# Unread multiplications ahead of a cross-attention kernel's first matmuls and in three gaps near its end

**Profiler page.** One profiled execution on the slowest core, in us unless ns is written; L12 is line 12 of the kernel. 1 busy time (PEld: TensorE's weight loads), 2 busy tenths in 40 slices (PEclk: granted clock), 3 DMA queues, 4 the chain that ended last, 5 costly groups with the idle time before them and its releaser, 6 DMA issues.

```text
span 1385.0 us, 58994 instructions
## 1 busy us (share of the span) xinstructions
PE 1362.3 (98%) x25464; PEld 1054.5 (76%) x25464; DVE 1064.5 (77%) x2257; ACT 1002.8 (72%) x2207; POOL 735.5 (53%) x852
## 2 busy tenths in 40 slices
PE   8999999999999999999999999999999999999996
PEld 6778777777777777777787777777777777777875
DVE  3478777977778877779777779777788777787876
ACT  3577777777777677777677777777776777767885
POOL 5345456555456554466554565454565544655643
PEclk9999999999999999999999999999999999999998
DMA  5010010110000010100100100101010011010000
GB/s 149 18 30 17 18 26 24 27 27 23 27 18 27 27 26 24 28 17 27 27 23 27 27 18 27 27 23 27 18 27 27 23 27 32 12 40 19 7 23 13
DMA packets 46004, 37.03 MB, mean 27 GB/s; under 512 B 17073, under 2 KB 41521, under 8 KB 45745
## 3 DMA queue, kind: packets, MB, share of 16 engines
q1 hardware_dynamic: 44576, 32.89, 8.8%
q10 hardware_dynamic: 1168, 0.36, 0.1%
HBM read 16.42 MB, written 4.19 MB: 15 GB/s over the span
## 4 chain that ended last, share of the span: by engine, by line
PE 96%; ACT 2%; DVE 1%; issue 1%; DMA 0%; POOL 0%; POOLq 0%
PE psum L940 18%; PE psum L928 17%; PE psum L995 10%; PE psum L1013 8%; PE psum L955 8%; PE psum L977 7%; PE psum L1041 7%; PE psum L1005 5%; PE psum L966 5%; PE psum L1049 4%; PE psum L1018 3%; PE psum L947 2%; PE psum L1024 2%; ACT E L1127 1%; ACT E L1122 0%
## 5 line engine op out<-in xcount | busy, mean ns | idle before, releaser
L887 POOL TENSOR_TENSOR E<-E,st 128x512 f32<-128x512 f32 x488 | 497.1, 1043 | 168.3 <-DVE st L1223 157.1
L1122 ACT ACTIVATE E<-E,inv 128x512 f32<-128x512 f32 x384 | 273.4, 722 | 137.3 <-DVE E L1215 135.9
L1211 DVE TENSOR_REDUCE st<-psum 128x8 f32<-128x512 f32 x372 | 240.3, 673 | 148.3 <-PE psum L977 148.0
L1220 DVE TENSOR_REDUCE st<-E 128x8 f32<-128x512 f32 x488 | 321.1, 665 | 34.8 <-ACT E L1115 27.8
L1127 ACT COPY E<-psum 128x512 f32<-128x512 f32 x512 | 275.1, 610 | 35.5 <-PE psum L995 35.4
L940 PE MATMUL psum<-wv,cT 128*128 128x374 f32 (+1 forms) x768 | 273.3, 486 | 0.0
L1215 DVE TENSOR_TENSOR E<-psum,st 128x512 f32<-128x512 f32 x372 | 248.2, 677 | 0.3
L928 PE MATMUL psum<-cT,wk 128*128 128x256 f32 x1024 | 242.4, 385 | 4.8 <-DMA wk<-in_L_xattn_Wk 4.7
L899 POOL TENSOR_TENSOR nt<-nt,powers 128x2 f32<-128x2 f32 (+1 forms) x102 | 19.8, 194 | 424.2 <-DVE nt L1250 402.7
L928 PEld LDWEIGHTS psum<-cT,wk 128*128 128x128 f32 x1024 | 193.0, 191 | 39.5 <-DMA cT<-in_ctx_t 4.7
L940 PEld LDWEIGHTS psum<-wv,cT 128*128 128x128 f32 x768 | 138.1, 189 | 73.2 <-ACT V L1083 8.5
(11 more groups left out here) (63 smaller groups left out, 1613.5 us busy)
## 6 DMA issues: line engine op xcount, KB each, us to landing
KB<-K SPq DMA_DIRECT2D x1536, 8.0 KB
cT<-in_ctx_t SPq DMA_DIRECT2D x32, 256.0 KB, 2.8
xq<-in_x_t SPq DMA_DIRECT2D x32, 128.0 KB, 2.2
out<-xT SPq DMA_DIRECT2D x30, 128.0 KB, 1.8
wk<-in_L_xattn_Wk SPq DMA_DIRECT2D x3, 256.0 KB, 6.0
wv<-in_L_xattn_Wv SPq DMA_DIRECT2D x2, 374.0 KB, 8.7
wq<-in_L_xattn_Wq SPq DMA_DIRECT2D x1, 512.0 KB, 7.7
wo<-in_L_xattn_Wo SPq DMA_DIRECT2D x1, 512.0 KB, 4.5
```

The source lines that it names most:

```text
L887: e.tensor_tensor(E3, E3, wide(stat[s][u][:, 16:24]), ALU.mult).then_inc(g_nrm.sem, 1)
L1122: e.activation(E[s][u][:, :], E[s][u][:, :], ACT.Exp, scale=inv[s][:, u // 2:u // 2 + 1]).then_inc(a_exp.sem, 1)
L1211: e.tensor_reduce(stat[s][u][:, 0:8].rearrange("p (r h) -> p r h", r=2), scores_of[g, l, u], AX, ALU.max).then_inc(d_max.sem, 1)
L1220: e.tensor_reduce(stat[s][u][:, 8:16], heads(E[s][u][:, :]), AX, ALU.add).then_inc(d_sum.sem, 1)
```

**Timings so far.**

| | before |
|---|---|
| median of 3 runs | 1385.8 us (1385.37 to 1388.51) |
| profiled execution, its own time | 1386.79 us |
| its span | 1385.0 us |
| TensorE matmul (PE) busy | 1362.3 us, 98% |
| VectorE (DVE) busy | 1064.5 us, 77% |
| ScalarE (ACT) busy | 1002.8 us, 72% |
| GpSimd (POOL) busy | 735.5 us, 53% |
| chain that ended last | PE 96%, ACT 2%, DVE 1%, issue 1% |
| mean granted TensorE clock | 0.997 |

**Computes.**

```python
def layer0(x, ctx, mask_A, mask_B, Wq, Wk, Wv, Wo, bo, ids_A, ids_B):   # 16 heads of 64
    q, k, v = split_heads(x @ Wq), split_heads(ctx @ Wk), split_heads(ctx @ Wv)
    logits = q @ k.T / 8 + col_bias(mask_A, mask_B, ids_A, ids_B)
    return merge_heads(softmax(logits) @ v) @ Wo + bo + x

def layer(x, ctx, wq, wk, wv, wo, norm_w):      # layers 1 to 3: 16 query heads, 4 key heads, of 8
    xn = x * rsqrt(mean(x * x, -1) + 1e-5) * norm_w
    q, k, v = split_heads(xn @ wq), split_heads(ctx @ wk), split_heads(ctx @ wv)
    return x + merge_heads(softmax(q @ repeat(k).T / sqrt(8)) @ repeat(v)) @ wo
```

**Patch.** TensorE issues matmuls whose results nothing reads. Eight of 128x128 go ahead of its first step, on the tile `E[0][0]`, which VectorE sets to zero as its own first instruction. Further ones, of 128x256, use `ident` and the loaded `wk0`: four ahead of the first transposes of the last group in layer 3, one ahead of the second, and two ahead of the last group's output projection of part 1. Each writes the bank that the following step overwrites.

```diff
+FILLS = {("t", NG - 1, 3, 0): 4, ("t", NG - 1, 3, 1): 1, ("wo", NG - 1, 3, 1): 2}
...
+        d_blank = signal("d_blank", ["blank"])
...
         def tensor_program(e):
             w = Engine(e)
-
+            blank = E[0][0][:, 0:128]
+            w.wait_ge(d_blank, "blank")
+            for _ in range(8):
+                e.matmul(psum[:, 7, 0:128], blank, blank, start=True, stop=True)
             for st in PE_ORDER:
                 kind, g, l, u = st
                 s, at = g % NS, bank_of[st]
@@
                 cTg, KTg, Vg, VBg = cT[g % NC], KT[g % NK], V[g % NV], VB[g % NVB]
+                if st in FILLS:
+                    w.wait_ge(l_ident, "ident")
+                    w.wait_ge(l_wk[0], 0)
+                    emptied(w, before[st][0])
+                    for _ in range(FILLS[st]):
+                        e.matmul(bank[:, 0:T], ident[:, :], wk0[:, 0, 0:T], start=True, stop=True)
                 if kind == "k":
                     w.wait_ge(l_c[g % NC], g)
                     w.wait_ge(l_wk[u], u)
@@
         def vector_program(e):
             w = Engine(e)
+            e.memset(E[0][0][:, 0:128], 0.0).then_inc(d_blank.sem, 1)
             assert vector_setup(e, w) == setup_steps
             scaled = False
```

**Outcome.** Change in run time: -0.35%.

The changed kernel takes 1381.01 us (median of 6 runs, 1379.08 to 1381.97) against 1385.32 us before (6 runs). The ratio is 0.9965 with a 95% interval of 0.9955 to 0.9975: faster by 0.35%. The profiled execution took 1380.85 us, with a span of 1379.0 us and a mean granted clock of 1.000 where it had been 0.997.

A forecast was written before the change was run, and what follows sets the result against it. TensorE was taken to bound both the opening and the end; 1.9 us and 2.1 us saved sum to 4.0 us, less a little for a fall of the clock. That gave 1382.0 us, between 1380.8 and 1384.4.

The forecast's parts named there:

- The last step, from the sum to the chances: Whole kernel: from 4.0 us saved to chances of 0.42 faster by over 0.3%, 0.54 within 0.3%, 0.04 slower.
- The sum: Whole kernel: savings at the opening (1.9 us) and near the end (2.1 us) make 4.0 us.
- a little: Whole kernel: an unsized amount taken off the 4.0 us for a fall of the clock that may come anyway.
- the two places: The first k projections and the last pv matmuls, both bounded by TensorE: 1.9 and 2.1 us to be saved.
- The opening's slow start: First k projections: TensorE's rate doubles only some 4.3 us after it begins work; unread calls ahead save 1.9 us.
- Everything behind moves up: Behind the opening: all later work starts earlier by the 1.9 us saved, since TensorE stays on the chain.
- The end: Last pv matmuls: four calls fill 1.7 us of a 2.05 us gap, the clock stays at 1.00, saving 2.1 us.
- those three: Near the end: of these, the two calls ahead of wo (0.9 us) fit in their gap and give nothing.

The follow-up runs named there:

- The parts run alone: Against the kernel before: only the eight opening calls, 1383.66 us, ratio 0.9993; only the seven calls near the end, 1383.95 us, ratio 0.9992.

**Why the prediction was wrong where it was wrong.**

The kernel became faster, where no change by more than 0.3% had been called the likeliest outcome (0.54, against 0.42 for faster). The measured 0.35% has an interval of 0.25% to 0.45%. The main cause, shown in the traces: TensorE works at the full clock instead of half of it in two stretches that lie on the path, the first matmuls and the last pv matmuls. The first matmul that follows the k projections starts at 11.5 to 12.8 us in six profiled executions with the opening calls and at 13.7 and 14.4 us in two without; the stretch from the last scores to the end takes 9.7 to 9.8 us in five with the four calls and 11.7, 12.0 and 10.9 us in three without. The times agree: added to the opening calls, the four calls ahead of the first transposes took off 1.7 us, and the opening calls added to the calls near the end took off 2.4 us, each pair measured side by side, with intervals that just overlap.

- **The last step, from the sum to the chances, failed.** The sum was 4.0 us, 0.29% of 1385.8 us, so it lay at the bound of 0.3%. The prediction took a little off for a clock that may fall anyway, said 1382.0 us, and then gave the larger chance to no change. The time was 1381.01 us, 0.35% faster. The fall that the deduction was for came in none of the six runs of this measurement (mean clock 1.000 in each) and in two of twelve when the change was measured again. Nothing in the rows set one side of the bound above the other, and the experiments do not either: with the same change measured again beside 34 runs of the kernel before, the gain was 0.24% (0.15% to 0.33%). Its size, 3.3 to 4.9 us by the two ratios, is settled only that far. In the two profiles the two places give 1.5 and 2.0 us, 3.5 us or 0.25%, less than the forecast sum. What carried the first measurement past 0.3% is not found in them, and that its time lay so near 1382.0 us is in part luck.
- **The opening's slow start was read rightly.** The prediction read the half rate from the spacing of the instructions, although the granted clock read 1.00, and counted 1.9 us. On average q0 came at 12.1 us with the calls and at 14.06 us without: 1.9 us. In the profile of the changed kernel it was 1.5 us, since 1.07 us of the k projections still ran at half clock.
- **"Everything behind moves up" failed in some executions, at the k3 projection.** The k3 projection of the first group waits for all fourteen small loads, although it needs three of them. The last one, `bo`, landed at 21.7 to 22.3 us in the six executions with the opening calls, and at 21.0 and 21.1 us in the two without; why it came later is not known. The time from the first matmul on `xq` (q0) to k3 was 9.44 us where that load did not hold it, and 9.84, 10.22 and 10.44 us in three executions with the opening calls. With a wait for its own three loads it was 9.51 us although k3 came at 20.98 us. So 0.4 to 1.0 us of the opening's gain was given back in those three. Before the change `bo` landed at 21.1 us and k3 started at 23.13 us. That left 2.1 us, just enough for a start 1.9 us earlier, but in the profile of the change the load came 0.9 us later.
- **The end was sized rightly, 2.1 us forecast and 2.0 us in the trace.** The last stretch went from 11.71 to 9.73 us. The pv matmuls stopped being the limit, as forecast, and ScalarE's copies and VectorE's reciprocals took over. With the four calls near the end and not the other three it took 9.79 us, so those three gave nothing, as forecast. With the other three and not the four the clock fell again in the profile and in eight of ten runs. The four did not quite fit: they began 0.37 us into the gap of 2.05 us, took 1.99 us rather than 1.7, and the first transposes started 0.24 us later than before, which the second transposes did not inherit.
- **What was only allowed for as "a little": the clock does not fall at one fixed place.** In one execution with the end's calls it fell at 1358.56 us, ahead of them, for 6.8 us; in one without, it stayed down through the output projection as well. A mean clock of 1.000 was read in 40 of 47 runs that had the four calls, in two of ten that had only the other three near the end, and in none of 64 that had no calls near the end. In the repeated measurement of the change, ten runs at 1.000 average 1381.1 us and two at 0.999 took 1384.6 and 1386.6 us. The Trainium skill, "TensorE: Matmul & The Clock Gate" (section "What's actually happening"), says that the number of slow matmuls at a start varies from run to run of the same kernel. These traces agree: the full clock is first recorded at 8.79 and 10.30 us without the opening calls, and at 4.14 to 6.90 us in six executions with them.
- **The two profiles overstate the change.** Their spans differ by 6.0 us and 2.8 us of that arose between the first k3 and the last scores, where no instruction was changed. That middle took 1345.05 to 1348.28 us in the six executions with the opening calls and 1347.89 and 1349.76 us in the two without (the last one includes the early fall of the clock). Short stalls of TensorE that wait for nothing the profile shows, up to 1.6 us before, add up to 6.1 us of the middle before and 3.6 us after. They do not explain the 2.8 us by themselves, as its waits with a known cause rose from 3.1 to 5.3 us. The two executions without the opening calls stop at the same instructions (54.5 and 54.9 us, 155.5 and 156.6, 427.5 and 428.3, 890.3 and 891.6), and all six with them stop at another one for 0.99 to 1.26 us (634 to 638 us). All 49 stalls of 0.35 us or more end 1.2 to 1.6 us after a 16 KB transfer on the DMA queue that the profile names instruction. So the added calls may set where the stalls fall, by moving the instructions behind them; this was not tested.

What stays open: whether the earlier start also shortens the middle a little. The parts run alone gained 0.07% (-0.05% to 0.19%) and 0.08% (-0.02% to 0.17%), which adds to less than the 0.24% to 0.35% of the whole, and eight traces that differ by up to 4.7 us in the middle can't decide it. They do not speak for it: the middle averages 1346.7 us in the six with the opening calls, and is 1347.9 us and, less the 3.4 us that the early fall of the clock cost, 1346.3 us in the two without.

**What to carry to other kernels.**

Read a slow start from the spacing of the matmuls, not from the clock column, and look for gaps of TensorE ahead of the last dense stretch: unread matmuls that fill a gap no other work can fill cost nothing when they fit, and here they mostly kept the stretch behind them at full clock. Take their length, and the wait for the bank that they write, from the trace. Before counting the gain of an earlier start as passed on, list the loads that the next steps wait for with their landing times over several executions, above all one counter that covers many loads. Where the sum lies at the bound between two outcomes, share the chances about evenly, and take a term that hangs on the clock as an average over executions rather than from one profile.

**What the runs showed of the hardware.**

- After a gap of 2.05 us the granted clock went to 0.50 in all three profiled executions that left that gap open near the end, 0.4, 0.6 and 1.6 us after the gap had ended. It stayed there for 6.8 us, to the end of the execution, and for 3.4 us. It also fell once with no gap over 0.53 us in the 3 us ahead of it, where the kernel before had the same gaps and kept 1.00. The Trainium skill, "TensorE: Matmul & The Clock Gate" (section "A second HAM failure mode: psum-queue depth-cycling"), tells of a clock that swings because of many short idle times between groups of matmuls; this one execution is in line with it, and no experiment here isolated it.
- Sixteen unread instructions of 128x128 by 128 columns took 3.78 us at the half clock, 0.24 us each, twice the 0.119 us that the same shape needs at the full one. Their operands were zeros, and in all six executions the full clock was still recorded within 5.9 us of the first of them.
- Two gaps of 0.61 and 1.50 us behind the four calls did not bring the clock down in the execution that left them open.
- TensorE's longer stalls with no recorded wait often came at the same instruction in executions with the same opening, and all 49 of 0.35 us or more in the eight traces ended 1.2 to 1.6 us after a 16 KB transfer on the queue named instruction had ended. There were 201 such transfers for 50,928 matmuls and weight loads before the change, about 253 to a transfer. That they carry TensorE's instructions is a reading of these figures, not tested.
